# Eight mixed blocks on eight cores: the cross attention and the router are cut into column halves, the query projection gets a bank for each feature chunk, the residual is held in another layout, and the PE gets products of ones to run ahead of some of its waits

## The chip, the cores and the metric

One Trainium2 chip, all of its eight cores, one launch. Each core holds one quarter of the rows (64 of 256) of one of the two batches. The cores don't talk to each other; every one writes its own 64 x 512 part of the output. The metric is the device time in microseconds (us) of the slowest core. The changes in question lie in the last 40 us of the program.

## The reference, cut to what matters

Eight blocks follow each other, each of the form `x = x + f(layernorm(x))`, on x of 2 x 256 x 512 and a context of 2 x 512 x 512. The last three are those that the change touches:

```python
# block 5: gated feed forward with 4-bit weights, dim 512, hidden 1376
h = silu(x @ W1.T) * (x @ W3.T);  out = h @ W2.T
# block 6: one-head cross attention over the context ("features")
Q = text @ Wq.T + bq;  K = features @ Wk.T + bk        # 512 features
attended = softmax(Q @ K.T / sqrt(512)) @ features     # 512 context rows
# block 7: router with 64 experts, 8 of them chosen
logits = flat @ router_weight.T + router_bias
scores = softmax(logits)
topk_w, topk_idx = top_k(scores, 8);  w_sum = topk_w.sum()
w_dense = zeros(T, 64).at[topk_idx].add(topk_w)
out = flat * w_sum + w_dense @ expert_bias
```

## The kernel before, in words

The program is written for each engine by hand. A list of steps (`blocks_of_steps`) is walked by every engine in the same order, and each engine's own `do` emits what it has to do in a step; semaphores with counted values tie the engines together. So the order of the work on an engine is the order of the steps, and an engine that waits holds up all that stands behind it on that engine. One queue, that of SyncE (SP), issues all DMAs.

PSUM has eight banks, named `Y[0..3]`, `T[0..1]` and `G[0..1]`. Block 5 leaves its result in `Y[0]` with the columns in the order (r, d): column r*128+d is feature 4*d+r. This is the product layout. The residual is `X[:, 0, :]`, with its features in their natural order.

What happens from there on, with the line numbers of the profile:

- `fold` (L1449, VectorE): X is added to `Y[0]`, read and written through a view with a step of four elements.
- `bn`/`xn`: mean and variance (L1283 to L1285, VectorE), the power -0.5 (L1591, GpSimd), the normalised `xn` (L1300, VectorE).
- `xT` (L761, PE): four 128x128 transposes of `xn` into a T bank, copied to `XC` for 64 columns (L1128, ScalarE), in block 7 to `XR` for 128 columns (L1126).
- `cq` (L1028, PE): the query projection, 4 x 4 products of 128x128, all in one G bank; one VectorE instruction adds the bias (L1519, `QC`). `raw_R` is the weight, brought by one DMA (L676) in block 5.
- `cs` (L1035, PE): scores, four products of 128x512 in `Y[1]`; row maximum (L1522), its negative scaled (L1523), exponential with row sum (L1218, ScalarE, `prob_c`).
- `ct` (L1041, PE): four transposes of `prob_c`; copy `PC` (L1222, ScalarE). `cpv` (L1048, PE): four products of 128x512 with the context rows `raw_Q`; L1528 (VectorE) scales by the inverse sum and adds to X.
- `bn`, `xn`, `xT` again, then `rl` (L1055, PE): the router's logits, four products with 64 columns; `choose` (L1532 to L1544): bias, maximum, exponential (L1225, ScalarE), its inverse sum, the scaled scores, the eight largest of them, and `r_dense`, the chosen scores with zeros elsewhere.
- `rx` (L1546) adds xn times the chosen sum to X; `rt` (L1060, PE) transposes `r_dense`, L1228 (ScalarE) copies it, `rm` (L1065, PE) multiplies it by the experts' biases, L1549 (VectorE) adds that to X, and one DMA (L708) writes 64 rows out.

A float32 product is two MATMUL records in the trace, a float32 transpose one; so `cq` shows 32 records, `cs` and `cpv` 8 each.

## Time and profile before

| | |
|---|---|
| Time, median of 2 runs | 727.93 us (725.82 and 730.05) |
| The profiled execution, slowest core | 730.02 us |
| its span, from the first to the last instruction | 728.1 us (core 5) |
| spans of the other cores | 716.4 to 724.8 us |
| PE busy over the span | 664.7 us (91%) |
| VectorE, ScalarE, GpSimd busy | 443.7, 341.7, 269.4 us |

The span is shorter than the time of its execution by 1.9 us, which lie around it. A busy PE is one with a product under way; the granted clock says how fast it is let run: 1.00 is 2.4 GHz, 0.50 is 1.2 GHz. The averages hide the tail: over the whole span PE is busy for 91%, and from 688 us to the end it waits for other engines in turns. In the timeline a group of like instructions is one line, with its number (x8) and the time from the start of the first to the end of the last.

### The profile page before, as it was taken

How to read it: one execution, taken by the hardware profiler on the slowest of the kernel's cores; microseconds unless marked ns; L12 is line 12 of the kernel's file. 1: busy time of each engine (PE TensorE's matmuls, PEld its weight loads, DVE VectorE, ACT ScalarE, POOL GpSimd, SP SyncE). 2: the span in 40 equal slices, each digit the busy share in tenths (PEclk: the TensorE clock that was granted, in tenths of full speed). 3: DMA queues.
4: the chain of work that ended last, by engine and by line, in shares of the span. 5: the costliest groups of instructions: out<-in, count | busy, mean ns of one | idle time of the engine just before them, and what ended most of it. 6: DMA issues, size and time to landing. Idle time of an engine off the chain costs nothing.

```text
span 728.1 us, 10136 instructions; the slowest of 8 cores (716.4 to 728.1 us)
## 1 busy us (share of the span) xinstructions
PE 664.7 (91%) x3771; PEld 559.8 (77%) x3771; DVE 443.7 (61%) x803; ACT 341.7 (47%) x742; POOL 269.4 (37%) x240
## 2 busy tenths in 40 slices
PE   3799899999999999999997799999999999899874
PEld 1587687988888988898875678887988889679452
DVE  5567645676776777677774478524444439777403
ACT  3454526665665666566662233535567447310000
POOL 3397704353444444344451266203333327400000
PEclk9999999999999999999999798999999999999875
DMA  7444410212111111111103144106332454688400
GB/s 217 145 174 136 183 59 0 88 56 90 59 59 59 59 59 59 59 59 58 59 1 116 59 173 173 59 9 225 113 117 117 174 187 160 213 300 268 160 1 7
DMA packets 15120, 79.49 MB, mean 109 GB/s; under 512 B 2272, under 2 KB 2400, under 8 KB 7904
## 3 DMA queue, kind: packets, MB, share of 16 engines
q1 hardware_dynamic: 15072, 78.84, 31.1%
q8 instruction: 31, 0.51, 0.3%
q14 instruction: 17, 0.14, 0.1%
HBM read 78.70 MB, written 0.13 MB: 108 GB/s over the span
## 4 chain that ended last, share of the span: by engine, by line
PE 72%; DVE 11%; issue 8%; ACT 4%; POOL 2%; DMA 2%; SPq 0%; ACTq 0%; POOLq 0%; DVEq 0%
PE banks L718 18%; PE banks L720 18%; PE banks L719 18%; PE banks L911 6%; PE banks L869 3%; PE banks L1001 3%; PE banks L1010 2%; DVE w_dn_lo L1374 1%; DVE w_B_lo L1374 1%; DMA pk<-in_packed_w 1%; PE banks L944 1%; ACT w_B_hi L1121 1%; ACT w_A_hi L1121 1%; POOL w_B_lo L1563 1%; PE banks L761 1%
## 5 line engine op out<-in xcount | busy, mean ns | idle before, releaser
L1563 POOL TENSOR_TENSOR w_B_lo<-raw_B,w_B_hi 128x320 fp32r<-128x320 f32 (+4 forms) x58 | 89.2, 1546 | 79.1 <-ACT w_B_hi L1121 79.1
L1617 POOL TENSOR_SCALAR prob<-prob,rinv 128x768 f32<-128x768 f32 x80 | 72.3, 907 | 91.9 <-DVE rinv L1408 91.9
L1563 POOL TENSOR_TENSOR w_A_lo<-raw_A,w_A_hi 128x320 fp32r<-128x320 f32 (+4 forms) x45 | 62.1, 1383 | 99.6 <-ACT w_A_hi L1121 99.6
L1203 ACT ACTIVATE PT_hi<-banks 128x384 fp32r<-128x384 f32 x160 | 69.7, 488 | 30.6 <-PE banks L911 30.3
L1250 DVE TENSOR_TENSOR PT_lo<-banks,PT_hi 128x384 fp32r<-128x384 f32 x160 | 81.0, 546 | 0.4 <-ACT PT_hi L1203 0.3
L911 PE MATMUL banks<-ident,prob 128*128 128x128 f32 x480 | 66.9, 275 | 10.6 <-DVE PT_lo L1250 7.1
L1196 ACT ACTIVATE prob<-banks,nbias 128x768 f32<-128x768 f32 x64 | 57.9, 904 | 39.5 <-DVE nbias L1396 39.4
L911 PEld LDWEIGHTS banks<-ident,prob 128*128 128x128 f32 x480 | 54.5, 141 | 14.2 <-POOL prob L1617 9.2
L1396 DVE TENSOR_REDUCE nbias<-banks 128x1 f32<-128x768 f32 x64 | 60.1, 941 | 0.0
L718 PE MATMUL banks<-KX_hi,QX_hi 128*128 128x512 f32 (+1 forms) x160 | 56.0, 350 | 0.0
L718 PE MATMUL banks<-H_hi,w_A_hi 128*128 128x256 f32 x176 | 52.3, 297 | 3.1 <-issue 1.5
L719 PE MATMUL banks<-KX_lo,QX_hi 128*128 128x512 f32 (+1 forms) x160 | 54.3, 340 | 0.0
L720 PE MATMUL banks<-KX_hi,QX_lo 128*128 128x512 f32 (+1 forms) x160 | 54.3, 340 | 0.0
L718 PE MATMUL banks<-PT_hi,VX_hi 128*128 128x512 f32 (+1 forms) x144 | 53.3, 370 | 0.0
L720 PE MATMUL banks<-PT_hi,VX_lo 128*128 128x512 f32 (+1 forms) x144 | 51.2, 356 | 0.0
L719 PE MATMUL banks<-PT_lo,VX_hi 128*128 128x512 f32 (+1 forms) x144 | 51.0, 354 | 0.0
L720 PE MATMUL banks<-H_hi,w_A_lo 128*128 128x256 f32 x176 | 50.4, 286 | 0.0
L719 PE MATMUL banks<-H_lo,w_A_hi 128*128 128x256 f32 x176 | 50.3, 286 | 0.0
L1121 ACT ACTIVATE w_B_hi<-raw_B 128x512 fp32r<-128x512 f32 (+2 forms) x58 | 47.0, 829 | 4.4 <-PE banks L720 4.2
L1591 POOL TENSOR_TENSOR rstd<-var,neg_half 128x1 f32<-128x1 f32 x13 | 8.5, 656 | 107.7 <-DVE var L1285 107.7
L1374 DVE TENSOR_TENSOR w_B_lo<-raw_B,w_B_hi 128x192 fp32r<-128x192 f32 (+3 forms) x46 | 36.9, 805 | 14.6 <-ACT w_B_hi L1121 14.0
L1250 DVE TENSOR_TENSOR OX_lo<-banks,OX_hi 128x512 fp32r<-128x512 f32 x16 | 11.1, 692 | 48.8 <-ACT OX_hi L1208 48.8
(265 smaller groups left out, 1685.1 us busy)
## 6 DMA issues: line engine op xcount, KB each, us to landing
raw_B<-in_w_o SPq DMA_DIRECT2D x15, 1024.0 KB, 6.0
raw_A<-in_w_q SPq DMA_DIRECT2D x12, 1024.0 KB, 6.1
scale<-in_scale_w SPq DMA_DIRECT2D x6, 1024.0 KB, 12.5
raw_A<-in_w_ex SPq DMA_DIRECT2D x4, 1024.0 KB, 6.4
raw_B<-in_w_ex SPq DMA_DIRECT2D x4, 1024.0 KB, 5.9
raw_A<-in_w_gu SPq DMA_DIRECT2D x6, 512.0 KB, 4.1
raw_C<-in_w_k SPq DMA_DIRECT2D x3, 1024.0 KB, 8.7
raw_Q<-in_w_q SPq DMA_DIRECT2D x3, 1024.0 KB, 8.2
```

Source lines behind the costliest of these rows:

```text
L718: nc.tensor.matmul(o, a[0], b[0], start=start, stop=False)
L719: nc.tensor.matmul(o, a[0], b[1], start=False, stop=False)
L720: return nc.tensor.matmul(o, a[1], b[0], start=False, stop=stop)
L911: m = nc.tensor.transpose(t[:, m_ * P:m_ * P + P], probs(block, u)[:, kk:kk + P], ident[:, :])
L1121: copy(w[slot][0][:, at:end], raw[slot][:, at:end], ACT.Copy).then_inc(sem("hi_" + slot), 1)
L1196: copy(probs(block, u)[:, :], S[u % 2], ACT.Exp, bias=nbias[:, u % 4:u % 4 + 1], scale=scale, accum_out=rsum[:, u % 4:u % 4 + 1]).then_inc ...
L1203: copy(turned_probs(block, u, 0, half), src, ACT.Copy).then_inc(sem("hi"), 1)
L1250: tt_(dst, src, f32(hi_), ALU.subtract).then_inc(sem(done), 1)
L1374: tt_(w[slot][1][:, at:end], raw[slot][:, at:end], f32(w[slot][0][:, at:end]), ALU.subtract)\
L1396: nc.vector.reduce_max(nbias[:, u % 4:u % 4 + 1], S[u % 2], AX.X, negate=True).then_inc(sem("bias"), 1)
L1563: return nc.gpsimd.tensor_tensor(dst, src, f32(hi_), ALU.subtract)
L1617: nc.gpsimd.tensor_scalar(p[:, :], p[:, :], rinv[:, u % 4:u % 4 + 1], 1.0, ALU.mult, ALU.mult)\
```

## The change

It does the following, all of it from the end of block 5 on:

1. **Residual in product layout.** While block 5 runs, ScalarE copies X through the (r, d) view into `x_turn` (the tile `prob_c`, which is not yet in use). `fold`, the statistics and `xn` of block 6 then work on `x_turn`, contiguous, and VectorE writes it back to X through the strided view after `xn`. The rows of the query weight have to match that order, so `raw_R` comes by four DMAs of 32 partitions, each partition in four pieces of 2 KB, where before it was one DMA with 8 KB a partition.
2. **Query banks.** `cq` writes each feature chunk to a bank of its own (`QB`), and VectorE adds the bias (and multiplies by the scale) chunk by chunk.
3. **Halves.** Scores, maximum, exponential, transposes and their copy go in two halves of 256 columns, in `Y[1]` and `Y[2]`; the copy `PC` moves from ScalarE to VectorE; `cpv` waits for each half apart.
4. **Router.** 64 rows in place of 128 in every step; the eight largest are taken from the logits, so this doesn't wait for the exponential; `r_dense` holds the unscaled exponentials, and the inverse sum is applied in the last add. `rm`, the last add and the output DMA go in two halves of 256 columns.
5. **Products of ones.** `warm(bank, n)`: n bf16 products of 128x512, ones by ones, into the T bank that the coming transposes overwrite. 12 ahead of the transposes of `xn` in block 6 and 7, 5 ahead of those of the probabilities, 8 ahead of that of `r_dense`. They stand ahead of the wait for the transposes' operand.

```diff
+WARMING = {"xT6": 12, "ct": 5, "xT7": 12, "rt": 8}
...
+        x_turn = prob_c
+        QB = [Y[0], Y[2], Y[3], G[0]]
+        SCORES = [Y[1][:, 0:2 * P], Y[2][:, 0:2 * P]]
...
+                        for kt in range(KT):
+                            src = ins[dram][i].rearrange("(n r) (k d) -> k n r d", r=4, k=KT)[kt]
+                            sp.dma_start(raw[slot][kt * P // 4:kt * P // 4 + P // 4, :].rearrange("n (r d) -> n r d", r=4), src).then_inc(sem("dma_" + slot), 16)
...
+            def warm(bank, n):
+
+                for _ in range(n):
+                    nc.tensor.matmul(bank, ones_bf[:, :], ones_bf[:, :].unsqueeze(1).to_broadcast([P, KT, P]), start=True, stop=True)
...
+                    t = bank_t()
+                    if k == "xT" and block > 5:
+
+                        warm(t, WARMING["xT" + str(block)])
                     pe.wait_ge(sem("xn"), c.at("xn", tt + 1 - tiles_of(block)))
-                    t = bank_t()
...
-                    pe.wait_ge(sem("dma_R"), 16)
+                    pe.wait_ge(sem("dma_R"), 16 * KT)
                     pe.wait_ge(sem("t_done"), c.at("t_done"))
-                    g = bank_g()
+                    pe.wait_ge(sem("g_done"), c.at("g_done"))
                     for dt in range(KT):
                         for kt in range(KT):
-                            m = nc.tensor.matmul(g[:, dt * P:dt * P + P], raw["R"][:, kt * D + dt * P:kt * D + dt * P + P],
+                            m = nc.tensor.matmul(QB[dt][:, 0:P], raw["R"][:, kt * D + dt * P:kt * D + dt * P + P],
                                                  two_copies(XC[:, kt, :]), start=kt == 0, stop=kt == KT - 1)
-                    m.then_inc(sem("g_full"), 1)
+                        m.then_inc(sem("cq_full"), 1)
...
+                    for half in range(2):
+                        for dt in range(KT):
+                            if half == 0:
+                                pe.wait_ge(sem("cq_done"), dt + 1)
+                            m = nc.tensor.matmul(SCORES[half], QC[:, dt, :], KC[:, dt, half * 2 * P:half * 2 * P + 2 * P], start=dt == 0, stop=dt == KT - 1)
+                        m.then_inc(sem("c_full"), 1)
...
+                    if block == 5:
+                        act.wait_ge(sem("x_kept"), 1)
+                        copy(x_turn[:, :], X[:, 0, :].rearrange("p (d r) -> p r d", r=4), ACT.Copy).then_inc(sem("x_turn"), 1)
...
-                    x = X[:, 0, :].rearrange("p (d r) -> p r d", r=4)
-                    chain(tt_(x, Y[0].rearrange("p (r d) -> p r d", r=4), x, ALU.add))
+                    dve.wait_ge(sem("x_turn"), 1)
+                    chain(tt_(x_turn[:, :], Y[0], x_turn[:, :], ALU.add))
...
+                        dve.wait_ge(sem("cq_full"), dt + 1)
+                        ts(QC[:, dt, :], QB[dt][:, 0:P], bias_c[:, 0, dt:dt + 1], D ** -0.5, ALU.add, ALU.mult).then_inc(sem("cq_done"), 1)
...
+                    stt(r_dense[own, :], r_left[own, :], -BIG, r_exp[own, :], ALU.is_le, ALU.mult).then_inc(sem("r_dense"), 1)
...
+                        stt(X[own, 0, at], G[c.even("g_full", half)][own, 0:D // 2], r_stat[own, 3:4], X[own, 0, at], ALU.mult, ALU.add)\
+                            .then_inc(sem("g_done"), 1)
```

On TensorE, from the query projection to the value product, there stood before (`XC` the transposed input, `raw_R` the query weight, `QC` and `KC` queries and keys, `prob_c` the probabilities, `raw_Q` the context rows):

```order
L1028 MATMUL banks<-XC,raw_R 128x128 [waits g_done,t_done,dma_R]
L1028 MATMUL banks<-XC,raw_R 128x128 x15
L1035 MATMUL banks<-KC,QC 128x512 [waits g_done]
L1035 MATMUL banks<-KC,QC 128x512 x3
L1041 MATMUL banks<-ident,prob_c 128x128 [waits t_done,c_exp]
L1041 MATMUL banks<-ident,prob_c 128x128 x3
L1048 MATMUL banks<-raw_Q,PC 128x512 [waits g_done,t_done,dma_Q]
L1048 MATMUL banks<-raw_Q,PC 128x512 x3
```

and now stands:

```order
L1054 MATMUL banks<-XC,raw_R 128x128 [waits g_done,t_done,dma_R]
L1054 MATMUL banks<-XC,raw_R 128x128 x15
L1063 MATMUL banks<-KC,QC 128x256 [waits cq_done] x4
L1063 MATMUL banks<-KC,QC 128x256 x4
L768 MATMUL banks<-ones_bf 128x512 [waits t_done]
L768 MATMUL banks<-ones_bf 128x512 x4
L1073 MATMUL banks<-ident,prob_c 128x128 [waits c_exp,t_done]
L1073 MATMUL banks<-ident,prob_c 128x128
L1073 MATMUL banks<-ident,prob_c 128x128 [waits c_exp,t_done]
L1073 MATMUL banks<-ident,prob_c 128x128
L1081 MATMUL banks<-raw_Q,PC 128x512 [waits t_done,g_done,dma_Q]
L1081 MATMUL banks<-raw_Q,PC 128x512
```

The scores' products wait for one query chunk each in place of all, they are eight with 256 columns where there were four with 512, and five products of ones stand between them and the transposes, which wait for the exponentials half by half.

On TensorE, from the transposes of `xn` into the router, there stood before (`r_raw` the router's weight, `XR` the transposed input, `r_T` the transposed choice, `eb_raw` the experts' biases):

```order
L761 MATMUL banks<-ident,xn 128x128 [waits t_done,xn]
L761 MATMUL banks<-ident,xn 128x128 x3
L1055 MATMUL banks<-r_raw,XR 128x64 [waits g_done,t_done,dma_r]
L1055 MATMUL banks<-r_raw,XR 128x64 x3
L1060 MATMUL banks<-ident,r_dense 64x128 [waits t_done,r_dense]
L1065 MATMUL banks<-eb_raw,r_T 128x512 [waits g_done,t_done,dma_eb]
```

and now stands:

```order
L768 MATMUL banks<-ones_bf 128x512 [waits t_done]
L768 MATMUL banks<-ones_bf 128x512 x11
L787 MATMUL banks<-ident,xn 128x128 [waits xn]
L787 MATMUL banks<-ident,xn 128x128 x3
L1088 MATMUL banks<-r_raw,XR 64x64 [waits g_done,t_done,dma_r]
L1088 MATMUL banks<-r_raw,XR 64x64 x3
L768 MATMUL banks<-ones_bf 128x512 [waits t_done]
L768 MATMUL banks<-ones_bf 128x512 x7
L1094 MATMUL banks<-ident,r_dense 64x64 [waits r_dense]
L1100 MATMUL banks<-eb_raw,r_T 64x256 [waits g_done,t_done,dma_eb]
L1100 MATMUL banks<-eb_raw,r_T 64x256 [waits g_done]
```

Twelve products of ones have come ahead of the wait for `xn`, eight between the logits and the transpose of `r_dense`, ahead of its wait, and the last product is cut in two.

On VectorE, in the router, there stood before (`r_top` the eight largest, `r_left` the values without them, `r_stat` the small sums and their inverses):

```order
L1532 TENSOR_TENSOR r_log<-banks,r_bias 128x64 [waits g_full,dma_rb]
L1536 TENSOR_REDUCE r_stat<-r_log 128x1 [waits g_done]
L1537 TENSOR_SCALAR r_stat<-r_stat 128x1 [waits dve]
L1539 RECIPROCAL r_stat<-r_stat 128x1 [waits r_exp]
L1540 TENSOR_SCALAR r_sc<-r_exp,r_stat 128x64 [waits dve]
L1541 MAX r_top<-r_sc 128x8 [waits dve]
L1542 MATCH_REPLACE r_left<-r_top,r_sc 128x64 [waits dve]
L1543 SCALAR_TENSOR_TENSOR r_dense<-r_left,r_sc 128x64 [waits dve]
L1544 TENSOR_REDUCE r_stat<-r_top 128x1
L1546 SCALAR_TENSOR_TENSOR X<-xn,r_stat,X 128x512 [waits dve]
L1549 TENSOR_TENSOR X<-banks,X 128x512 [waits g_full,dve]
```

and now stands:

```order
L1577 TENSOR_TENSOR r_log<-banks,r_bias 64x64 [waits g_full,dma_rb]
L1581 MAX r_top<-r_log 64x8 [waits g_done]
L1582 TENSOR_SCALAR r_stat<-r_top 64x1 [waits dve]
L1583 MATCH_REPLACE r_left<-r_top,r_log 64x64
L1585 SCALAR_TENSOR_TENSOR r_dense<-r_left,r_exp 64x64 [waits r_exp,dve]
L1587 RECIPROCAL r_stat<-r_stat 64x1 [waits r_dense]
L1588 TENSOR_REDUCE r_stat<-r_dense 64x1
L1589 TENSOR_TENSOR r_stat<-r_stat 64x1 [waits dve]
L1591 SCALAR_TENSOR_TENSOR X<-xn,r_stat,X 64x512 [waits dve]
L1596 SCALAR_TENSOR_TENSOR X<-banks,r_stat,X 64x256 [waits g_full,dve]
L1596 SCALAR_TENSOR_TENSOR X<-banks,r_stat,X 64x256 [waits g_full]
```

The search for the eight largest has moved ahead of the wait for the exponential (`r_exp`), and inverse and sum have moved behind `r_dense`.

## Rows read from the trace of the kernel before

**Rows 1.** Cores: the longest span, and its mean granted clock
```profile
core 5: 728.1 us, clock 0.962
```

**Rows 2.** Windows, core 5: length; PE, PEld, DVE, ACT, POOL busy (instructions); clock; DMA; GB/s
```profile
676.00:684.00 8.00, 8.00 (x19) 3.61 (x19) 3.30 (x6) 1.67 (x2) 0.00 (x0) 0.83 0.67 273
684.00:690.00 6.00, 4.05 (x10) 1.52 (x8) 1.84 (x3) 0.00 (x0) 0.00 (x0) 1.00 0.00 0
694.00:697.00 3.00, 3.00 (x16) 3.00 (x16) 0.00 (x0) 0.00 (x0) 0.00 (x0) 0.50 0.00 0
...
708.00:711.00 3.00, 3.00 (x4) 1.02 (x4) 0.00 (x0) 0.00 (x0) 0.00 (x0) 0.50 0.00 0
719.00:725.00 6.00, 2.60 (x4) 0.63 (x3) 2.83 (x12) 0.71 (x3) 0.00 (x0) 0.50 0.00 0
```

**Rows 3.** Timeline, core 5, cross attention to scores: start, length, instruction, idle before
```profile
688.09 1.05 DVE L1449 TENSOR_TENSOR X<-banks,X 128x512 f32<-128x512 f32 x1 [7.69 <-PE banks L1010]
...
691.54 1.11 PE L761 MATMUL banks<-ident,xn 128*128 128x128 f32 x4 [3.50 <-DVE xn L1300]
692.70 0.38 ACT L1128 ACTIVATE XC<-banks 128x256 f32<-128x256 f32 x1 [14.48 <-PE banks L761]
...
693.18 5.81 PE L1028 MATMUL banks<-XC,raw_R 128*128 128x128 f32 x32 [0.52 <-issue]
...
699.85 3.70 PE L1035 MATMUL banks<-KC,QC 128*128 128x512 f32 x8 [0.85 <-DVE QC L1519]
```

**Rows 4.** Timeline, core 5, from the scores to the value product
```profile
703.59 0.69 DVE L1522 TENSOR_REDUCE stat_c<-banks 128x1 f32<-128x512 f32 x1 [3.79 <-PE banks L1035]
...
704.50 0.69 ACT L1218 ACTIVATE prob_c<-banks,stat_c 128x512 f32<-128x512 f32 x1 [11.42 <-DVE stat_c L1523]
...
705.33 0.66 PE L1041 MATMUL banks<-ident,prob_c 128*128 128x128 f32 x4 [1.78 <-ACT prob_c L1218]
706.02 0.60 ACT L1222 ACTIVATE PC<-banks 128x512 f32<-128x512 f32 x1 [0.75 <-PE banks L1041]
...
706.72 5.37 PE L1048 MATMUL banks<-raw_Q,PC 128*128 128x512 f32 x8 [0.73 <-issue]
```

**Rows 5.** Timeline, core 5, the router and the last add
```profile
717.19 1.94 PE L1055 MATMUL banks<-r_raw,XR 128*128 128x64 f32 x8 [0.73 <-issue]
719.24 0.23 DVE L1532 TENSOR_TENSOR r_log<-banks,r_bias 128x64 f32<-128x64 f32 x1 [3.95 <-PE banks L1055]
...
720.42 0.16 DVE L1539 RECIPROCAL r_stat<-r_stat 128x1 f32<-128x1 f32 x1 [0.51 <-ACT r_exp L1225]
...
721.49 0.23 DVE L1543 SCALAR_TENSOR_TENSOR r_dense<-r_left,r_sc 128x64 f32<-128x64 f32 x1
...
721.77 0.42 PE L1060 MATMUL banks<-ident,r_dense 128*64 128x128 f32 x1 [2.63 <-DVE r_dense L1543]
721.82 0.75 DVE L1546 SCALAR_TENSOR_TENSOR X<-xn,r_stat,X 128x512 f32<-128x512 f32 x1
...
722.60 2.04 PE L1065 MATMUL banks<-eb_raw,r_T 64*128 64x512 f32 x2 [0.41 <-issue]
724.75 0.69 DVE L1549 TENSOR_TENSOR X<-banks,X 128x512 f32<-128x512 f32 x1 [2.18 <-PE banks L1065]
```

**Rows 6.** Groups by form, core 0, the value product
```profile
L1048 PE MATMUL banks<-raw_Q,PC 128*128 128x512 f32 x8 | 3.7, 602 | 0.7 <-issue 0.7
```

**Rows 7.** Timeline, core 5, 128x128 products of the up projections at clock 1.00
```profile
655.33 1.06 PE L1001 MATMUL banks<-XP,raw_R 128*128 128x128 f32 x8
...
656.22 1.06 PE L1001 MATMUL banks<-XP,raw_Q 128*128 128x128 f32 x8
```

**Rows 8.** Groups by form, core 5, bf16 products at the start
```profile
L779 PE MATMUL banks<-ctx_q,xq_T 128*128 128x512 bf16 x8 | 3.6, 628 | 0.0
```

**Rows 9.** DMA issues, core 5: KB each, us to landing
```profile
ctx_raw<-in_ctx SPq DMA_DIRECT2D x1, 1024.0 KB, 8.9
...
raw_R<-in_w_xq SPq DMA_DIRECT2D x1, 1024.0 KB, 10.9
```

More of the change, by code:

```diff
@@ L167, in adds @@
         return {"g_full": 1, "g_done": 1, "hi": 1}
-    if k in ("Wo", "Wp", "PP", "gate", "qmm", "ck", "cq", "cpv", "rl", "rm", "fold4"):
+    if k in ("Wo", "Wp", "PP", "gate", "qmm", "ck", "cpv", "rl", "fold4"):
         return {"g_full": 1, "g_done": 1}
@@ L1037, in do @@
                 elif k == "ct":
-                    pe.wait_ge(sem("c_exp"), 1)
                     t = bank_t()
-                    for m_ in range(CT):
-                        m = nc.tensor.transpose(t[:, m_ * P:m_ * P + P], prob_c[:, m_ * P:m_ * P + P], ident[:, :])
-                    m.then_inc(sem("t_full"), 1)
+                    warm(t, WARMING["ct"])
+                    for half in range(2):
+                        t = bank_t(half)
+                        pe.wait_ge(sem("c_exp"), half + 1)
+                        for m_ in range(2):
+                            at = (2 * half + m_) * P
+                            m = nc.tensor.transpose(t[:, m_ * P:m_ * P + P], prob_c[:, at:at + P], ident[:, :])
+                        m.then_inc(sem("t_full"), 1)
@@ L1063, in do @@
                     pe.wait_ge(sem("t_done"), c.at("t_done"))
-                    g = bank_g()
-                    nc.tensor.matmul(g, r_T[:, :], eb_raw[:, :], start=True, stop=True).then_inc(sem("g_full"), 1)
+                    for half in range(2):
+                        pe.wait_ge(sem("g_done"), c.at("g_done", half - 1))
+                        nc.tensor.matmul(G[c.even("g_full", half)][0:OWN, 0:D // 2], r_T[:, :], eb_raw[:, half * (D // 2):half * (D // 2) + D // 2],
+                                         start=True, stop=True).then_inc(sem("g_full"), 1)
             def units_ahead(block, u, units):
@@ L1545, in do @@
+                    dve.wait_ge(sem("r_dense"), 1)
+                    nc.vector.reciprocal(r_stat[own, 3:4], r_stat[own, 2:3])
+                    chain(nc.vector.reduce_sum(r_stat[own, 4:5], r_dense[own, :], AX.X))
+                    chain(tt_(r_stat[own, 0:1], r_stat[own, 4:5], r_stat[own, 3:4], ALU.mult))
                 elif k == "rx":
-                    chain(stt(X[:, 0, :], xn[:, 0, :], r_stat[:, 4:5], X[:, 0, :], ALU.mult, ALU.add))
+                    chain(stt(X[own, 0, :], xn[own, 0, :], r_stat[own, 0:1], X[own, 0, :], ALU.mult, ALU.add))
@@ L1547, in do @@
                 elif k == "rm":
-                    dve.wait_ge(sem("g_full"), c.at("g_full", 1))
-                    tt_(X[:, 0, :], G[c.even("g_full")], X[:, 0, :], ALU.add).then_inc(sem("g_done"), 1)
+                    for half in range(2):
+                        at = slice(half * (D // 2), half * (D // 2) + D // 2)
+                        dve.wait_ge(sem("g_full"), c.at("g_full", half + 1))
+                        stt(X[own, 0, at], G[c.even("g_full", half)][own, 0:D // 2], r_stat[own, 3:4], X[own, 0, at], ALU.mult, ALU.add)\
+                            .then_inc(sem("g_done"), 1)
```

106 lines of the change are left out of this document (55 added, 51 removed).

## The prediction

> **What bounds the kernel now.** I read the spans of the cores first: the slowest is core 5 with 728.1 us [rows 1], in an execution of 730.02 us, so 1.92 us lie outside the span. The page shows PE at 91% over the whole, but the change only touches what comes after 688 us, so I went on to the timeline of core 5 from there, and to windows for the clock. In the timeline the reader is to see a relay: one engine works at a time. PE's last product of block 5 is followed by the fold at 688.09, and PE starts again after 3.50 us of idle [rows 3]. Then come the projection, 0.85 us of wait for its bias, the scores, 3.13 us in which maximum, exponential, transposes and copy follow each other (703.59 to 706.72) [rows 4], the value product, and the same once more in the router [rows 5]. Nothing is hidden there, so every us taken out of this chain comes off the end; and no DMA is waited for.
>
> The windows show a second thing. The granted clock is 1.00 from 684 to 690, 0.50 from 694 to 697, where PE is busy all the time, 0.50 again from 708 to 711, in the middle of the value product, and 0.50 from 719 to 725 [rows 2]. Each fall comes after PE stood for some us. The same eight records of the value product took 3.7 us on core 0 [rows 6] and 5.37 on core 5 [rows 4]. So the tail has two costs: the length of the chain, and products at half speed after its waits.
>
> **The change, part by part** (core 5, from its own durations).
>
> *Fold and layout.* 1.05 us [rows 3] becomes an add of the same size with contiguous operands, like that at 724.75, 0.69 [rows 5]: -0.36. ScalarE's copy into `x_turn` falls in block 5, behind whose `XP` copy ScalarE waits for the first gate product; without this cover it would cost about 0.6 to 1.05, the copy at 706.02 and the strided fold being the nearest rows. VectorE's write-back of X (0.6 to 1.05 by the same rows) stands ahead of the first query bias, which isn't due until the first chunk of the projection is done, about 2 us after `xn`: nothing.
>
> *Query weight.* One issue becomes four on SP, and `raw_Q`'s is queued behind them. `raw_R` landed 10.9 us after its issue among other loads, and the context, 1 MB in 2 KB pieces, took 8.9 at the start [rows 9]. It is issued at 669.4 and first needed at 693. Even at twice 10.9 it lands at 691.2: nothing, with cq due about 692.4; `raw_Q` isn't due before 702.
>
> *Projection and scores.* From 693.18 to the maximum at 703.59 there are 10.41 us. At clock 1.00, eight records of 128 columns start 0.89 us apart from the next eight, at 655.33 and 656.22 [rows 7], 0.111 each; 32 make 3.56. The scores follow at once: their first three products of a half need chunks that are long done, and the last bias (about 0.3) lies beside them. Four products of 512 columns took 3.70 with the drain [rows 3]; in eight of 256 the columns are the same. 3.56 + 3.70 = 7.26: -3.15, of which 0.85 is the wait that goes and the rest clock and drain.
>
> *Maximum to value product, 3.13 us.* From VectorE's 0.69 at 512 columns and 0.23 at 64 [rows 5] I put 256 at 0.42. Maximum of the second half and the minimum of both: 0.42 + 0.22 (0.22 is what lies between maximum and exponential now, 704.50 - 703.59 - 0.69). The exponential, 0.83 until PE starts, becomes two of about 0.58, since ScalarE's 512 and 256 columns are 0.60 and 0.38 [rows 3, 4]. Two transposes 0.44, then the value product, whose first half was copied meanwhile. 0.64 + 1.16 + 0.44 + 0.03 = 2.27: -0.86. The bounds: -0.3 if both exponentials cost 0.83, -1.3 if each costs half of it.
>
> *Value product.* 5.37 to the 3.7 of core 0: -1.67.
>
> *Transposes and copies.* Four transposes took 1.11 at 691.54 and 0.66 at 705.33 [rows 3, 4]; for blocks 6 and 7 that is -0.45 twice. `XR` with 256 columns instead of 512: -0.22.
> The Trainium skill (TensorE: Matmul & The Clock Gate, Part 4: PE-mode transpose) says that the full clock does not take hold for transposes. By that the two gains of 0.45 would be nothing and the sum 0.9 smaller; the trace has transposes 1.7 times faster at clock 1.00, so the row decides.
>
> *Logits.* 717.19 to 719.24 is 2.05, at clock 0.50. Eight records at half that pitch save 0.88; with half as many stationary columns at most 1.3. I take -0.95.
>
> *Choice.* VectorE stood ready with the exponential at 720.42 and began `r_dense` at 721.49; inverse, scaling, search and replacement leave this stretch: -1.07. The search now lies beside the exponential.
>
> *Last part.* From `r_dense` to the last add, 721.77 to 724.75, there are 2.98 us. Now two legs run: VectorE with inverse, sum, product and `rx` (0.16 + 0.2 + 0.15 + 0.75 and gaps, 1.4), and PE with a transpose, a copy, and 256 columns, 1.4 at full clock and 2.0 at half. The last add of 0.69 becomes two of 0.42, and SP issues two DMAs, the second when the first has gone: +0.3. Together -1.2 (bounds -0.7 and -1.6). Behind the last add the 2.66 us to the end of the span stay.
>
> *Products of ones.* The price is where they end later than the operand comes. At the start of the program bf16 products of 512 columns stand (3.6 - 0.6) / 7 = 0.42 us apart [rows 8]; that is the pace of a slow clock, and half of it 0.21. Twelve are 2.6 us in a wait of 3.50 - 0.36 = 3.14. Five are 1.1 in 1.78 less some 0.5. Eight are 1.7 in 2.63 - 1.07 = 1.56 plus the 0.3 of the drain before: it just fits, and I price all four at nothing. At half clock the twelve take 5.0, the eight 3.4, and they hold up the transposes behind them: 1.4, 0.4, 1.4 and 1.5 us late, 4.7 in all.
>
> Sum: 0.36 + 3.15 + 0.86 + 1.67 + 0.90 + 0.22 + 0.95 + 1.07 + 1.2 = 10.4. Against its own time, 730.02 - 10.4 = 719.6. The median of the runs shown is 2.1 lower. A slowest core that had the luck of core 0's value product gains 1.7 less, so I take 10.0 off the median: 727.93 - 10.0 = 717.9 us, 1.4% less.
>
> **The rivals.**
>
> *The clock falls all the same.* For it: between the end of the twelve and the projection PE has only four transposes in some 2.2 us, and before the change a stand of 3.4 us with four transposes in it (end of scores to 706.72) let the clock fall on core 5, and not on core 0. Against it: 2.2 is shorter. Once, on the slowest core, it costs what it cost the value product, 1.7: 719.6. If ones count for nothing, the clock runs as before; then 0.45 + 2.2 + 1.67 + 0.45 + 0.9 + 0.7 are lost and the eight come 1.5 late: 7.9, leaving 2.5, 725.4.
>
> *A lower clock under load.* From 676 to 684 PE was busy without a gap and was granted 0.83 [rows 2]. If the denser tail is treated so, its 12 us or so of streaming grow by a factor 1 / 0.81: +2.8, 720.7. Against it: the clock was back at 1.00 before the tail began, in a stretch just as busy.
> The Trainium skill (TensorE: Matmul & The Clock Gate, Seeing it yourself) describes a current limit that slows a die when three of its cores run dense products, and says that operands of all ones don't trip it. By that the fillers would not bring it about, the projections might.
>
> *Slower than before.* The fillers run at 0.50 and stand in the way, in all four places, 4.7 us late. Without the full clock, projection and scores take 14.2 instead of 10.41 and the value product 7.3 instead of 5.37, against 3.1 of shortened chain: 730.02 + 7.4, on the median 735.3. It turns from gain to loss where, beside the four late fillers, scores and value product both lose the full clock that they have now. Against it: PE comes to the first filler with 1.00.
>
> *The shortening is larger.* Halves that overlap better than I price, the logits at -1.3, the end at -1.6, and fewer unlucky falls of the clock over eight cores would make 12 to 13: 715.
>
> **How the numbers follow.** The forecast 0.63 (own range 715.5 to 720.0), the clock falling once 0.11, ones that count for nothing 0.08, the lower clock 0.07, larger 0.08, slower than before 0.03. The range from 714.0 to 723.0 leaves out the two last ends and most of the case of 725.4. A change of 2% (about what a measurement tells from none) would need less than 713.4 or more than 742.5. The first takes the larger case and a high run of before, 0.07; the second only the slow rival and more, 0.02; the rest, 0.91, is within 2%.
>
> **What would show it.** Right: clock 1.00 from the end of block 5 to the last products; the scores starting with no idle time behind the projection; about 7.3 us from the projection's start to the second maximum, 3.7 for the value product; the transposes of `xn` waiting for VectorE and not for the ones ahead of them; fold to last add 26.3 us instead of 36.7. Wrong: windows at 0.50 or 0.81 in the tail, a transpose that starts right behind the last product of ones, a wait for `raw_R`, or gaps at the halves that eat their gain. A time outside 714 to 723 with the clock held would mean that my durations for halves are off.

## The result and the profile after

| | before | changed |
|---|---|---|
| Time, median | 727.24 us (10 runs) | 720.29 us (11 runs) |
| The profiled execution | 730.02 us | 720.69 us |
| its longest span | 728.1 us (core 5) | 718.6 us (core 5) |
| spans, mean of the eight cores | 721.8 us | 713.6 us |
| fold to VectorE's last end, mean (lowest, highest) | 35.95 us (34.4, 37.4) | 26.66 us (26.65, 26.66) |
| block 5, from its `xn` to the fold, mean | 34.70 us | 36.21 us |

The ratio is 0.9901, with a 95% interval of 0.988 to 0.9922: 1.0% faster, 7.0 us, within 2%. The forecast was 717.9 us, 10.0 less than before, with a range of 714.0 to 723.0. In many executions of the experiments the clock was lower on some cores long before the tail and the time longer: comparisons of times leave those out (with too few left no ratio is given), and of the two profiles taken in one, quarters and no ones, the undisturbed cores are named below.

Both executions have core 5 as their slowest, so it can be held against [rows 1 to 5]. The cores of the changed kernel, the slowest and the one that will matter below:

```profile
core 2: 714.0 us, clock 0.982
core 5: 718.6 us, clock 0.972
```

The clock of core 5 in windows (columns: window, busy us of PE, PEld, DVE, ACT, POOL, then the granted clock, the DMA share and GB/s):

```profile
676.00:684.00 8.00, 7.66 (x23) 3.66 (x22) 3.78 (x6) 1.67 (x2) 0.00 (x0) 0.81 1.01 225
684.00:690.00 6.00, 6.00 (x17) 2.56 (x18) 0.67 (x1) 0.00 (x0) 0.00 (x0) 1.00 0.18 69
690.00:694.00 4.00, 2.94 (x16) 1.53 (x15) 2.14 (x6) 0.38 (x1) 0.55 (x1) 1.00 0.00 0
694.00:697.00 3.00, 3.00 (x29) 3.00 (x28) 1.05 (x3) 0.00 (x0) 0.00 (x0) 1.00 0.03 5
703.00:708.00 5.00, 4.85 (x16) 2.12 (x15) 1.70 (x6) 0.00 (x0) 0.00 (x0) 1.00 0.00 0
708.00:714.00 6.00, 4.81 (x29) 2.25 (x26) 2.76 (x13) 0.82 (x3) 0.55 (x1) 1.00 0.00 0
```

Where [rows 2] had 0.50 in the projection, the value product and the router, there is 1.00 up to 714. What is still low is block 5 itself, 0.81 from 676 to 684, as it was before (0.83).

Core 5's timeline, from the last products of block 5 to the last add:

```profile
686.55 2.74 PE L1036 MATMUL banks<-dq,inT 128*128 128x512 f32 x6
689.13 2.75 PE L768 MATMUL banks<-ones_bf 128*128 128x512 bf16 x12
689.33 0.69 DVE L1487 TENSOR_TENSOR prob_c<-banks,prob_c 128x512 f32<-128x512 f32 x1 [5.61 <-PE banks L1036]
692.42 0.66 PE L787 MATMUL banks<-ident,xn 128*128 128x128 f32 x4 [0.54 <-DVE xn L1335]
693.60 3.81 PE L1054 MATMUL banks<-XC,raw_R 128*128 128x128 f32 x32 [0.52 <-issue]
697.24 3.62 PE L1063 MATMUL banks<-KC,QC 128*128 128x256 f32 x16
...
700.90 0.42 DVE L1561 TENSOR_REDUCE stat_c<-banks 128x1 f32<-128x256 f32 x1 [1.30 <-PE banks L1063]
702.26 0.86 PE L1073 MATMUL banks<-ident,prob_c 128*128 128x128 f32 x4 [0.32 <-ACT prob_c L1255]
703.28 3.67 PE L1081 MATMUL banks<-raw_Q,PC 128*128 128x512 f32 x8 [0.15 <-DVE PC L1567]
...
706.79 2.75 PE L768 MATMUL banks<-ones_bf 128*128 128x512 bf16 x12
710.21 0.66 PE L787 MATMUL banks<-ident,xn 128*128 128x128 f32 x4 [0.67 <-DVE xn L1335]
711.38 0.65 PE L1088 MATMUL banks<-r_raw,XR 128*64 128x64 f32 x8 [0.52 <-issue]
711.96 1.90 PE L768 MATMUL banks<-ones_bf 128*128 128x512 bf16 x8
712.14 0.22 DVE L1577 TENSOR_TENSOR r_log<-banks,r_bias 64x64 f32<-64x64 f32 x1 [1.99 <-PE banks L1088]
713.37 0.22 DVE L1585 SCALAR_TENSOR_TENSOR r_dense<-r_left,r_exp 64x64 f32<-64x64 f32 x1 [0.39 <-ACT r_exp L1259]
713.80 0.24 PE L1094 MATMUL banks<-ident,r_dense 64*64 64x64 f32 x1
...
714.39 1.04 PE L1100 MATMUL banks<-eb_raw,r_T 64*64 64x256 f32 x4 [0.35 <-issue]
715.11 0.87 DVE L1596 SCALAR_TENSOR_TENSOR X<-banks,r_stat,X 64x256 f32<-64x256 f32 x2 [0.25 <-PE banks L1100]
```

Three things are to be seen. The transposes of `xn` still wait for VectorE, 0.54 and 0.67 us, though twelve products of ones stand ahead of them, so the ones end in time. The scores (697.24) follow the projection with no wait. And the transpose of `r_dense` (713.80) starts right behind the eight ones, 0.43 us after `r_dense` starts (713.37); in the kernel without ones it is 0.37 at most, so the eight end some 0.06 us too late.

Beside each other, in us on core 5:

| term | before | forecast | measured |
|---|---|---|---|
| fold | 1.05 | 0.69 | 0.69 |
| projection to last maximum | 10.41 | 7.26 | 7.30 (693.60 to 700.90) |
| last maximum to value product | 3.13 | 2.27 | 2.38 (to 703.28) |
| value product's gain | | -1.67 | -1.70 |
| four transposes, twice | 1.11 | 0.66 | 0.66 |
| copy XR | 0.60 | 0.38 | 0.38 |
| logits to `r_log` | 2.05 | 1.10 | 0.76 (711.38 to 712.14) |
| `r_log` to transpose of `r_dense` | 2.53 | 1.46 | 1.66 (to 713.80) |
| transpose to end of last add | 3.67 | 2.47 | 2.18 (to 715.98) |

The measured gains are 0.36 + 3.11 + 0.75 + 1.70 + 0.90 + 0.22 + 1.29 + 0.87 + 1.49 = 10.69 us, where 10.4 were forecast, and from the fold to VectorE's last end it is 37.35 - 26.66 = 10.69. The tail does what was said. But the fold begins 1.24 us later than in [rows 3], and 10.69 - 1.24 is the 9.5 us by which the longest span shrank. Of the 1.24, 0.56 lie in block 5 (36.57 before, 37.13 now, on core 5) and 0.68 ahead of its `xn`.

So one question is block 5, where the forecast had put every price at nothing, and which is 1.5 us longer in the mean of the cores. On core 2, where it grew most (34.23 to 38.65 us), the changed kernel shows:

```profile
662.87 0.33 SPq L711 DMA_DIRECT2D scale<-in_scale_w  x1
663.24 2.78 SPq L690 DMA_DIRECT2D raw_R<-in_w_xq  x4
...
674.95 1.90 DVE L1544 TENSOR_TENSOR dq<-dq,scale 128x512 f32<-128x512 int32 x3 [3.04 <-DMA scale<-in_scale_w]
676.76 0.68 DVE L1385 TENSOR_TENSOR inT<-silu,banks 128x512 f32<-128x512 f32 x1
677.59 4.19 PE L1036 MATMUL banks<-raw_B,inT 128*128 128x512 f32 x6 [2.69 <-DVE inT L1385]
681.57 3.10 PE L1036 MATMUL banks<-dq,inT 128*128 128x512 f32 x6
```

and the kernel before, on the same core:

```profile
667.91 0.33 SPq L695 DMA_DIRECT2D scale<-in_scale_w  x1
668.28 0.52 SPq L676 DMA_DIRECT2D raw_R<-in_w_xq  x1
...
676.50 1.90 DVE L1506 TENSOR_TENSOR dq<-dq,scale 128x512 f32<-128x512 int32 x3 [1.39 <-DMA scale<-in_scale_w]
678.32 0.68 DVE L1347 TENSOR_TENSOR inT<-silu,banks 128x512 f32<-128x512 f32 x1
679.14 2.81 PE L1010 MATMUL banks<-raw_B,inT 128*128 128x512 f32 x6
```

`scale` is the last chunk of the expert scales, issued just ahead of the query weight `raw_R`. VectorE dequantises with it; behind that, on the same engine, stands `inT`, and PE's product `raw_B,inT` waits for `inT`. Before, VectorE began 8.59 us after the issue of `scale`, and PE had no wait. With `raw_R` in four DMAs it is 12.08 us, and PE waits 2.69. Then its clock is lower too: the six products take 4.19 us where they took 2.81, and the six behind them 3.10. Core 2 of the changed kernel, in windows:

```profile
668.00:676.00 8.00, 6.89 (x28) 3.67 (x26) 2.44 (x5) 1.67 (x2) 0.00 (x0) 1.00 1.06 224
680.00:684.00 4.00, 4.00 (x8) 1.64 (x7) 0.00 (x0) 0.00 (x0) 0.00 (x0) 0.71 0.03 14
```

### The profile page after: what moved, and what is told of

It reads as the page before. It is cut to its first block, busy times and chain, and to the rows that moved or that the text cites. A ratio compares the mean times of both kernels' runs of the same rounds, so it can differ in the third digit from the quotient of the medians.

```text
span 718.6 us, 10244 instructions; the slowest of 8 cores (708.1 to 718.6 us)
## 1 busy us (share of the span) xinstructions
PE 664.7 (92%) x3818; PEld 559.2 (78%) x3818; DVE 445.7 (62%) x811; ACT 341.5 (48%) x744; POOL 269.3 (37%) x240
## 4 chain that ended last, share of the span: by engine, by line
PE 65%; DVE 12%; issue 7%; DMA 7%; ACT 5%; POOL 3%; SPq 0%; ACTq 0%; POOLq 0%; DVEq 0%
PE banks L736 18%; PE banks L738 17%; PE banks L737 17%; PE banks L937 6%; DMA scale<-in_scale_w 3%; PE banks L895 2%; POOL w_B_lo L1611 2%; DMA raw_C<-in_w_k 1%; DVE w_dn_lo L1412 1%; DVE w_B_lo L1412 1%; ACT w_B_hi L1157 1%; DMA pk<-in_packed_w 1%; ACT w_A_hi L1157 1%; PE banks L970 1%; DMA raw_B<-in_w_o 1%
```

## The experiments

For block 5 three numbers tell the kernels apart: the time from the issue of the last `scale` to VectorE's start on it (mean of the cores), the cores of eight on which PE waits at `raw_B,inT`, and the length of block 5, which is 34.03 us at its shortest. The start on `scale` is not its landing: it is later where VectorE comes late itself.

The times in the expectations start from 720.3 us, the first median of the changed kernel. The experiments ran in four series of their own, on three chips, and most came out up to 4 us under the times expected. So ratios and rows are compared, not those times.

| kernel | query load | scale, us | cores that wait | block 5, mean us | ratio (interval) |
|---|---|---|---|---|---|
| before | one | 8.5 | 0 | 34.70 | 1 |
| ones alone | one | 8.5 | 1 | 34.22 | 0.9891 (0.9714 to 1.0067) |
| one load | one | 8.5 | 1 | 34.17 | 0.9853 (0.972 to 0.9985) |
| twice the ones | one | 8.5 | 1 | 34.24 | 0.9965 (0.9938 to 0.9992) |
| without the five | one | 8.8 | 0 | 34.04 | none |
| changed | four | 9.9 | 3 | 36.21 | 0.9901 (0.988 to 0.9922) |
| changed again | four | 9.3 | 5 | 34.61 | 0.9886 (0.9866 to 0.9906) |
| quarters (cores 0 to 3, 6, 7) | four, 8 KB pieces | 9.3 | 5 of 6 | 34.66 | none |
| no ones (cores 6 and 7) | four | 9.2 | 1 of 2 | 34.64 | none |
| column cuts | four, 128 partitions | 9.1 | 5 | 34.48 | 0.9853 (0.9826 to 0.988) |
| four late | four, later | 7.8 | 0 | 34.03 | 0.9843 (0.9797 to 0.989) |
| one late | one, later | 8.1 | 0 | 34.07 | 0.9848 (0.9798 to 0.9897) |
| one late again | one, later | 8.1 | 0 | 34.03 | 0.986 (0.9838 to 0.9882) |
| old router | one, later | 8.1 | 0 | 34.06 | 0.9883 (0.9867 to 0.9899) |

With one load in the old place PE waits on 3 of 40 cores, with four on 19 of 32, and with the loads later on none of 32.

**One load.** The rows of the weight are put into the product layout ahead of the launch, so one DMA brings them with 8 KB a partition.

```diff
-                        for kt in range(KT):
...
+                    sp.dma_start(raw[slot][:, 0:n], ins[dram][i]).then_inc(sem("dma_" + slot), 16)
...
-        "w_xq": tiled(v["L3_xattn_Wq"].T)[None],
+        "w_xq": v["L3_xattn_Wq"].T.reshape(1, P, KT * D),
```

> The changed kernel with the query weight laid out by the host in the order that the projection needs, so that it comes by one DMA of 8 KB a partition instead of four DMAs in 2 KB pieces; all else as changed. Theory L (the small pieces delay the last scale chunk, VectorE waits for it with the last gate product queued behind it, and PE waits at the down projection): VectorE's idle before the last dequantisation falls from 1.0 to 3.5 us back to the 0.6 to 1.4 of before, PE no longer stands at the third down product on any core (it stood 2.69 us on core 2, 0.35 on cores 1 and 5), the stretch from xn of block 5 to the fold falls from a mean of 36.2 to some 35 us, and the time from 720.3 to 719.0 to 719.8 (the slowest core had only part of the delay). Rival V (the longer block 5 came only from cores granted 0.81 there): PE's waits may go but the time stays at 720.3 within 0.5.

Block 5 fell to 34.02 to 34.53 us, `scale` came as early as before the change, and one core waits, for 0.27 us, where none was expected to. The tail stayed at 26.66. No core of this profile ran block 5 at 0.81, so by itself it doesn't rule out the rival; the repeat of the changed kernel below does.

**Quarters.** The same layout, in four DMAs of 32 partitions: this tells the cut from the 2 KB pieces.

```diff
+                        for q in range(4):
+                            at = slice(32 * q, 32 * q + 32)
+                            sp.dma_start(raw[slot][at, 0:n], ins[dram][i][at, :]).then_inc(sem("dma_" + slot), 16)
```

> As the run with one load, but the load is cut into four DMAs of 32 partitions, 8 KB a partition. It tells the number of DMAs from the size of their pieces. If the pieces cost: as the run with one load (VectorE idle 0.6 to 1.4 before the last dequantisation, time 719.0 to 719.8). If the number of DMAs or the confinement to 32 partitions costs: as changed, 1.0 to 3.5 us idle and 720.3.

The wait is there with 8 KB pieces too, on five of the six cores counted (0.35 to 0.87 us; cores 4 and 5, with mean clocks of 0.94, wait 2.66 and 1.77 and are left out). Core 7 of this kernel:

```profile
679.84 1.89 DVE L1543 TENSOR_TENSOR dq<-dq,scale 128x512 f32<-128x512 int32 x3 [2.29 <-DMA scale<-in_scale_w]
682.48 2.81 PE L1035 MATMUL banks<-raw_B,inT 128*128 128x512 f32 x6 [0.87 <-DVE inT L1384]
```

**The loads later.** The query weight, and the context rows behind it, are issued after the last gate product's step instead of ahead of it, once from the changed kernel (four late) and once from the one with one load (one late).

```diff
-           *dequantised(6), ("SC", 8), ("PK", 9), *dequantised(7), ("SC", 9), ("GT", 1), ("W", queries), ("W", rows),
-           *dequantised(8), *dequantised(9), ("GT", 2), *[("D2", kind) for kind in range(4)]]
+           *dequantised(6), ("SC", 8), ("PK", 9), *dequantised(7), ("SC", 9), ("GT", 1),
+           *dequantised(8), *dequantised(9), ("GT", 2), ("W", queries), ("W", rows), *[("D2", kind) for kind in range(4)]]
```

> The changed kernel with the query weight (four DMAs as changed) and the context rows issued behind the last gate products of block 5 instead of ahead of the last two dequantisations. Theory N (a load cut into four DMAs of 32 partitions slows the scale chunk that is in flight beside it): with the loads out of the way VectorE's idle before the last dequantisation falls below 1.0 us on all cores, PE stands nowhere at the down projection, the stretch from xn of block 5 to the fold is 34.0 to 34.3 us where the clock is 1.00; fold to end of the last add stays 26.66, and the projection doesn't wait for its weight (it lands some 11 us before). Rival: the scale chunk is late for another reason, and the idle time stays at 1 to 3.5 us.

> One load of 8 KB a partition, and both loads issued behind the last gate products. Theory N: as the run before, block 5 at 34.0 us on all cores at clock 1.00; time 1.0 to 1.5 us below the changed kernel's 720.3, that is 718.8 to 719.3, at a ratio of 0.988 to 0.989 against the kernel before; against the run with one load in the old place no difference that can be measured.

No core waits in either, and block 5 is 34.03 and 34.07 us in the mean. The ratio with one late load, 0.9848, lies under the 0.988 to 0.989 expected. Late, the cut costs nothing: on core 2 each of the four DMAs landed 5.2 us (median) after its issue, against 11.2 in the changed kernel. In the one with one late load a row warns the reader, on core 1:

```profile
670.19 1.90 DVE L1538 TENSOR_TENSOR dq<-dq,scale 128x512 f32<-128x512 int32 x3 [1.86 <-DMA scale<-in_scale_w]
672.00 0.68 DVE L1379 TENSOR_TENSOR inT<-silu,banks 128x512 f32<-128x512 f32 x1
672.99 2.74 PE L1030 MATMUL banks<-raw_B,inT 128*128 128x512 f32 x6
```

VectorE sat idle for 1.86 us for `scale`, yet `inT` ended at 672.68, and PE came to it at 672.99. An idle time costs nothing as long as its product is ready in time; 0.3 us more would have counted.

**The changed kernel and one late load again**, on one chip.

> The changed kernel once more, unaltered, to stand on the same chip as the two below. Theory (the query and router loads cut into four for every slice of 32 partitions delay the last chunk of expert scales, so VectorE waits before the last dequantisation): ratio to the kernel before about 0.990, fast runs 718.5 to 721.5 us; VectorE idle 1.0 to 3.5 us before the last dequantisation, TensorE idle 0.3 to 2.7 us at the last down product group but one on at least two cores; from the fold to VectorE's last end 26.66 us on all cores. Rival (the delay was an accident of one chip): block 5 at 34.0 us wherever the clock is not throttled, and the same time as the version with one late load.

> The changed kernel with the query weights as one late load, unaltered from its first run, beside the changed kernel on the same chip. Theory: ratio to the kernel before 0.983 to 0.988, 3 to 5 us under the changed kernel of this call; VectorE idle under 1.4 us before the last dequantisation, no idle of TensorE over 0.2 us at the last two down product groups, block 5 at 34.0 to 34.4 us, 26.66 us from the fold to VectorE's last end. Rival (the delay costs nothing that the median shows): both at the same ratio within 0.003.

The waits came again, on five cores (0.51 to 1.06 us), and not with the late load. Block 5 is 0.58 us longer in the mean. The ratios, 0.9886 and 0.986, differ by 0.0026 with overlapping intervals: by the letter of the expectation that is the rival's "within 0.003", and the medians are 1.4 us apart where 3 to 5 were expected. So the wait is shown, and its price in the time is not resolved by this pair. The spans say more: their mean over the eight cores is 711.9 to 712.6 us in the changed kernel's three executions and 710.8 to 711.3 in the three with the late load, in the mean 1.1 us apart (720.3 before). Since all of block 5 ran at clock 1.00 here, the waits don't need the lower clock. In the first profile of the changed kernel, cores 4 to 7 were at 0.81 for most of it (from 670 to 682 us) and cores 0 and 1 for some 4 us; in that of before, cores 4 and 5 were.

**Column cuts.** Four DMAs once more, but each over all partitions.

```diff
-                            at = slice(32 * q, 32 * q + 32)
-                            sp.dma_start(raw[slot][at, 0:n], ins[dram][i][at, :]).then_inc(sem("dma_" + slot), 16)
+                            at = slice(D * q, D * q + D)
+                            sp.dma_start(raw[slot][:, at], ins[dram][i][:, at]).then_inc(sem("dma_" + slot), 16)
```

> The query weights again in four DMAs at the place of the changed kernel, but each over all 128 partitions and a quarter of the columns (2 KB a partition). In the runs so far the last chunk of expert scales came 8.5 us after its issue (mean over the cores) beside one load, and 9.3 to 9.9 us beside four loads of 32 partitions; TensorE waited at the second last down product group on one core of eight or none against three to seven. Theory P (a load that fills few partitions is what holds the scales up): 8.3 to 8.7 us, a wait on one core at most, block 5 at 34.0 to 34.5 us. Rival (it is the number of DMAs and their packets): 9.2 us or more, a wait on three cores or more. Both: 26.66 us from the fold to VectorE's last end.

`scale` took 9.1 us, between the bounds of the two (8.7 and 9.2), and block 5's 34.48 fits theory P; but five cores wait, for 0.16 to 0.98 us, where P allowed one. So the wait doesn't need loads of few partitions: four DMAs over all partitions hold `scale` up too, if perhaps a little less. Its ratio, 0.9853, is no worse than that of one load, so in the time this wait doesn't show. What in four DMAs does it (the number of pieces, the way they share the DMA engines with `scale`) stays open.
The Trainium skill (DMA: Bandwidth & Descriptors, Rules for kernel authors) advises 128 partitions and at least 1 MiB for each DMA, for the highest bandwidth. No run here measured the bandwidth of the cut load; its pieces landed 8.7 to 11.5 us after their issue (median of the four on a core) and the whole one 9.8 to 13.3. What the runs show is a cost to the transfer in flight beside it.

**No ones.** All four groups of the changed kernel set to zero.

```diff
-WARMING = {"xT6": 12, "ct": 5, "xT7": 12, "rt": 8}
+WARMING = {"xT6": 0, "ct": 0, "xT7": 0, "rt": 0}
```

> The changed kernel without its 37 products of ones. Theory C (they keep the clock; 6 us of the gain are theirs): the clock falls to 0.50 in the projection and in the router on every core, the stretch from the fold to the end of the last add grows from 26.65 us to 31 to 33, and the time is 724.5 to 726.5. Rival S (the shortened chain alone leaves too little idle time for the clock to fall): no window at 0.50 before the router, time within 1 us of 720.3.

The tail is 28.94 to 31.48 us, 30.21 in the mean, and 31.42 and 31.48 on cores 6 and 7, the two with a mean clock of 0.974 (the others 0.93 to 0.94). The one time to be compared is 723.38 us. Five of the eight tails lie under the 31 to 33 expected. Core 7:

```profile
681.43 1.03 PE L787 MATMUL banks<-ident,xn 128*128 128x128 f32 x4 [3.22 <-DVE xn L1335]
682.98 6.36 PE L1054 MATMUL banks<-XC,raw_R 128*128 128x128 f32 x32 [0.52 <-issue]
...
695.22 3.67 PE L1081 MATMUL banks<-raw_Q,PC 128*128 128x512 f32 x8 [0.16 <-DVE PC L1567]
...
702.23 1.09 PE L787 MATMUL banks<-ident,xn 128*128 128x128 f32 x4 [3.35 <-DVE xn L1335]
707.27 1.93 PE L1100 MATMUL banks<-eb_raw,r_T 64*64 64x256 f32 x4 [0.35 <-ACT r_T L1262]
```

After a stand of 3.22 us the projection runs slowly (5.01 to 6.36 us on the eight cores), and after one of 3.35 the router does; the value product, 3.67, keeps its clock on all eight cores, behind a stand of 1.40 us.

**Ones alone.** The kernel before with the same four groups in the same places (`warm` as in the change), nothing else.

> The kernel before with the same four groups of products of ones put ahead of the same waits, nothing else changed. Theory C: the clock stays at 1.00 up to the last product, projection 3.8, value product 3.7, transposes 0.66, and the stretch from fold to end of the last add falls from 37.35 us on core 5 to 30 to 31; time 721 to 722.5. If the ones and the shortening only work together: the clock falls in some waits (3.4 us between scores and value product, only 1.1 us of it covered), and the time is 723.5 to 726.

The tail is 30.83 us on six cores, 30.93 in the mean; projection 3.81 and value product 3.67 us on all, as theory C has it. On cores 3 and 7 the clock fell even during the last eight ones, and they held up the transpose behind them (core 7; granted clock 0.55 from 710.03 to 713.3):

```profile
710.03 3.31 PE L750 MATMUL banks<-ones_bf 128*128 128x512 bf16 x8
713.14 0.42 PE L1069 MATMUL banks<-ident,r_dense 128*64 128x128 f32 x1
```

**Twice the ones** (24, 10, 24 and 16, with one load).

> One load, with twice the products of ones (24, 10, 24, 16) in the same four places. The trace gave 0.216 us for one at clock 1.00 and rooms of 3.3, 1.6, 3.4 and about 1.9 us. If they are a price once they overrun the wait: 24 take 5.2, 10 take 2.2, 16 take 3.5, so the operands wait 1.9 + 0.6 + 1.8 + 1.6 = 5.9 us, fold to end of the last add 32.5 us in place of 26.66, time about 725. If a running product of ones could be overtaken or hidden: 26.66.

The tail is 32.48 us on all cores, and the ratio 0.9965 (0.9938 to 0.9992). Core 5:

```profile
680.80 5.34 PE L762 MATMUL banks<-ones_bf 128*128 128x512 bf16 x24
685.98 0.60 PE L781 MATMUL banks<-ident,xn 128*128 128x128 f32 x4
```

The transposes follow with no wait, and the tail is 5.82 us longer, 5.8 expected. From here on each product of ones more would cost its 0.22 us.

**Without the five** ahead of the transposes of the probabilities (with one load).

> One load, without the five products of ones ahead of the transposes of the probabilities; the other 32 stay. Theory H (the halves alone keep that wait short enough; without any ones the value product still took 3.67 us on all cores): fold to end of the last add 26.66 on all cores, time as with one load. Rival: with the wait uncovered the clock falls in the value product on some cores, 5.3 us, and the stretch is 28.3 there.

Six cores had 26.66 us, cores 1 and 4 28.36. Core 1, after the same 1.40 us stand that did no harm above:

```profile
698.38 0.87 PE L1067 MATMUL banks<-ident,prob_c 128*128 128x128 f32 x4 [1.40 <-ACT prob_c L1249]
699.40 5.37 PE L1075 MATMUL banks<-raw_Q,PC 128*128 128x512 f32 x8 [0.15 <-DVE PC L1561]
```

So theory H falls. With the five the value product took 3.67 us on all 88 cores of eleven profiles, without them on 14 of 16 (these eight and the eight with no ones).

**The router of before**, in the kernel with one late load: 128 rows, the old order of the choice, one last product and one store.

```diff
-                    chain(nc.vector.max(r_top[own, :], r_log[own, :]))
...
+                    chain(nc.vector.reduce_max(r_stat[:, 0:1], r_log[:, :], AX.X))
...
+                    tt_(X[:, 0, :], G[c.even("g_full")], X[:, 0, :], ALU.add).then_inc(sem("g_done"), 1)
```

> The version with one late load, but with the router of the kernel before: all 128 rows, the probabilities normalised ahead of the choice, one last product and one store. By the rows of the kernel before with the ones put in (which had this router at a full clock, 6.74 us from the copy of XR to the last add against 4.60 us in the changed kernel, and an XR copy 0.22 us longer): 26.66 + 2.36 = 29.0 us from the fold to VectorE's last end, 29.4 us on a core where the clock falls during the last eight ones; the time 2.0 to 2.8 us above the version with one late load. Rival (the router's cuts are hidden behind the other adds and the store): under 1 us above it.

28.57 to 28.59 us on seven cores and 28.98 on core 4, where the clock fell in the last eight ones: the router's cuts are worth 1.9 us, not 2.36. The 6.74 us, from the start of the logits, were those of core 7 of the ones alone, where the clock had fallen; at full clock it is 6.31 (704.87 to 711.18 below) against 4.60, and with 0.22 for the copy of XR that makes 1.93. The rival (hidden, under 1 us) falls in the tail. The time can't say it: ratio 0.9883 (0.9867 to 0.9899) against 0.986 on the same chip. Core 5:

```profile
704.87 1.08 PE L1081 MATMUL banks<-r_raw,XR 128*128 128x64 f32 x8 [0.73 <-issue]
708.30 0.22 DVE L1582 SCALAR_TENSOR_TENSOR r_dense<-r_left,r_sc 128x64 f32<-128x64 f32 x1
710.49 0.69 DVE L1588 TENSOR_TENSOR X<-banks,X 128x512 f32<-128x512 f32 x1 [1.10 <-PE banks L1092]
```

The tail, mean of the cores in us, can now be laid out in a square:

| | without ones | with ones |
|---|---|---|
| chain of before | 35.95 | 30.93 |
| shorter chain | 30.21 | 26.66 |

The ones alone bring 5.0, the shorter chain alone 5.7, both together 9.3. By these means they overlap by 1.5 us: both take slow stretches out, and one that is gone can't be taken out again. The 30.21 is the least sure of the four: on its cores 6 and 7 alone it is 31.45, the shorter chain then brings 4.5 and there is no overlap. So the overlap is not shown; that each of the two brings 4 us or more by itself is. Of the shorter chain at full clock, 1.9 are the router and 2.3 (30.93 to 28.63) are the layout, the query banks and the halves.

## Why the prediction was right, and where it was wrong

*The relay and its two costs*, chain and clock: right, by the square above.

*The time*, 720.29 us, lies inside the range of 714.0 to 723.0 and 0.3 above the narrower 715.5 to 720.0 given to the forecast itself. It stands near the prices of two rivals, 719.6 and 720.7, but neither happened in the tail of core 5: the nearness is chance. The gain was 7.0 us and not 10.0, for the two steps that failed below.

*The terms on core 5*: 10.69 measured against 10.4. The step that was mis-sized most is the logits, 0.76 us where I took 1.10, so a gain of 1.29 at the bound of 1.3 for half the stationary columns. The last part gained 1.49 for 1.2, inside its bounds. The choice gained 0.2 less than forecast. `r_dense` starts 1.23 us after `r_log`, about as long as the exponential took to come before (1.18); the rest lies between `r_dense` and its transpose, 0.43 us from start to start where it was 0.28. The eight ones account for some 0.06 of it (0.37 in the kernel without ones), and what makes the other 0.09 is open. The halves gained 0.75 for 0.86.

*The ones cost nothing*: right in three places, by 0.54, 0.32 and 0.67 us of wait behind them. The eight don't quite fit: the transpose starts right behind them, which the prediction had named as a sign of being wrong, but the price is only some 0.06 us. The pace was partly luck: [rows 8] was read as that of a slow clock, and for that stretch (core 5, 16.7 to 20.3 us) the profile gives a granted clock of 1.00, so no row gave the halving to 0.21; in the tail they stand 0.216 apart. With the old router the eight are a risk: on three of sixteen cores of two kernels the clock fell in them, and on none of the 72 with the new router and eight ones.

*The rule on transposes*: the Trainium skill (TensorE: Matmul & The Clock Gate, Part 4: PE-mode transpose) says that the full clock does not take hold for them. Four take 0.66 us at a granted clock of 1.00 and 1.11 at 0.50 (core 5 before, 705.33 and 691.54), and 0.66 at 1.00 in both places of the changed kernel. So the measurement decides against it, and the sum was right to count 0.90 for them.

*The rival of the ones that count for nothing* was priced at 7.9 us lost. Taking them out cost 3.55 in the tail (30.21 less 26.66), 4.8 on cores 6 and 7. It had the value product slow again, as on core 5 before, and without ones that stayed at 3.67.

*The query weight: nothing*. This step failed. I asked when `raw_R` is due itself, and not what else is in flight beside it. The last `scale` is issued 0.37 us ahead of it; in [rows 9] the weight's own landing is all that I looked at. Cut in four, it makes `scale` 0.8 to 1.4 us later in the mean and up to 3.5 on one core; PE then waits on three to five cores of the changed kernel, 0.34 to 2.69 us. In the second profile, at clock 1.00, that is 0.6 us of block 5 in the mean. In the first, block 5 is 1.5 us longer than before. The waits on cores 1, 2 and 5 (3.4 us) and the slower products behind core 2's (1.7) make 5.1 us, over eight cores 0.64. The other 0.9 fits the lower clock, on cores 4 to 7 (and briefly 0 and 1) where before it was on two; since later profiles had that clock on no core in block 5, I don't put it to the change.

*10.0 off the median*: this failed too, by more. I took 0.4 off for the luck of other cores. Core 5's tail before, 37.35 us, was 1.4 above the mean of its cores (35.95), as the clock fell in different places on each (34.4 to 37.4). Another execution's slowest core starts from a shorter tail, and gains less: in the mean 9.3. Less the 1.5 of block 5 this is 7.8, against 7.0 measured; the mean span shrank by 8.2. The profiled execution of before was a long one in its mean span too, 721.8 us: in the four series of the experiments the mean over its executions was 720.0 to 720.5. Against the 713.4 of the changed kernel's eleven executions in the table at the top that is 6.6 to 7.1, an estimate across series, which would account for the rest. The profiled execution of before was 2.8 us over its median, that of the changed kernel 0.4: a profile of a program with random falls of the clock shows more to be gained than the median will give.

*The lower clock under load* did not come in the tail; no window of core 5 up to 714 us shows anything but 1.00.

*A better version*: with the late load the times were 714.67 to 717.51 us at first and 715.19 to 719.46 on repetition, ratios of 0.9848 and 0.986. It is faster than before. Its ratios lie under the 0.9901 and 0.9886 of the changed kernel, but on the one chip that ran both the intervals overlap.

## What to carry to other kernels

Where a load is cut or moved, look up which transfer is in flight beside it and how much slack its first user has, not only when the load itself is due. Where the granted clock falls after waits in different places on different cores, read the gain over all cores, not on the slowest one: it is their mean, and the spread that goes away. Fill a wait with products only as far as a row shows a wait left behind them; here twelve, five and twelve left 0.54, 0.32 and 0.67 us, eight overran by some 0.06, and the double cost 5.8 us.

## What the runs showed of the hardware

- Four DMAs of 256 KB in place of one of 1 MB, in flight beside another transfer of 1 MB, moved the start of the engine that waits for it to 9.1 to 9.9 us after its issue, from 8.5 to 8.8 (means of the cores of a profile), whether their pieces had 2 or 8 KB and whether they filled 32 partitions or 128.
- A wait of 2.69 us on PE in the middle of dense products was followed by a clock of 0.71 (680 to 684 us, core 2), and the six products behind it took 1.4 us more. One of 2.66 us (core 4 of quarters) was followed by 4.51 us for these six, one of 1.77 (core 5) by the usual 2.81.
- The clock fell in the eight ones themselves, behind 1.08 us of logits, and then they took 3.31 us for 1.90. The same sequence kept its clock on other cores of the same execution: with the same program and the same waits, a core may fall or not.
- The value product fell to 5.37 us on two of eight cores with ones in the other three places and none ahead of it, and on none of eight with no ones at all, behind the same 1.40 us of wait.
